# One attention unit's tail re-split over three engines, in a kernel with its loop written out

## What was changed

The loop over turns is written out in full. The second group of a unit ends as `(x - m)(1 + k s) + m`: ScalarE makes `1 + k s` in place after the sigmoid, VectorE multiplies it by `x - m` as before, and a subtraction of `-m` takes the place of the pass that multiplied by k and added x. The first group ends as before. The columns are halved a third time, from four to two rows, on GpSimd, and TensorE takes two column matmuls in place of four. The channel normalization moves from ScalarE to GpSimd, all but its first two operations, which read PSUM and now stand ahead of the spatial gate. The diff without declarations and waits at the start:

```diff
@@ -171,14 +174,8 @@
 
         def turns(eng, body):
 
-            first, last = 1, (UNITS - 4) // PER
-            for t in range(1 - XS, first * PER):
-                body(t, t % PER, t // PER)
-            with eng.Fori(first, last) as turn:
-                for q in range(PER):
-                    body(turn * PER + q, q, turn)
-            for t in range(last * PER, UNITS + 1):
-                body(t, t % PER, t // PER)
+            for t in range(1 - XS, UNITS + 1):
+                body(t, t % XS, t // XS)
 
         def loads(k, q, d):
 
...
@@ -289,12 +287,40 @@
                                         gate_hr[:, d, j].unsqueeze(2).to_broadcast([P, NB, W]),
                                         ALU.mult).then_inc(gp_done, 1)
 
+            def fold_columns(u):
+
+                pool.wait_ge(fold4_done, u + 1)
+                if later(u, 1):
+                    pool.wait_ge(pos_mm, u)
+                nc.gpsimd.tensor_tensor(fold2[:], fold4[:, :, 0:2], fold4[:, :, 2:4], ALU.add).then_inc(fold2_done, 1)
+
+            def channel_variance(u, s):
+
+                pool.wait_ge(ch_in, 2 * u + 2)
+                if later(u, 1):
+                    pool.wait_ge(ch_norm, u)
+                nc.gpsimd.tensor_tensor(ch[:, 1], ch[:, 0], ch[:, 0], ALU.subtract).then_inc(ch_var, 1)
+                pool.wait_ge(ch_var, 3 * u + 1)
+                nc.gpsimd.tensor_tensor(ch[:, 2], ch[:, 1], ch[:, 1], ALU.mult).then_inc(ch_var, 1)
+                pool.wait_ge(ch_var, 3 * u + 2)
+                if later(u, 1):
+                    pool.wait_ge(rstd_done, u)
+                nc.gpsimd.tensor_tensor(var_e[:, (s + 1) % 2, 2:4], ch[:, 2], consts[:, 4:6],
+                                        ALU.add).then_inc(ch_var, 1)
+
+            def channel_norm(u, s):
+
+                pool.wait_ge(rstd_done, u + 2)
+                if later(u, 1):
+                    pool.wait_ge(cgate_done, u)
+                nc.gpsimd.tensor_tensor(ch[:, 3], ch[:, 1], rstd[:, (s + 1) % XS, 2:4], ALU.mult).then_inc(ch_norm, 1)
+
             def rstd_power(u, s):
 
                 if real(u):
                     pool.wait_ge(var_done, u + 1)
                 if real(u - 1):
-                    pool.wait_ge(ch_var, 6 * (u - 1) + 6)
+                    pool.wait_ge(ch_var, 3 * (u - 1) + 3)
                 if later(u, XS):
                     pool.wait_ge(final, 2 * (u - XS) + 2)
                 first = 0 if real(u) else 2
...
@@ -312,6 +338,8 @@
                 a, sa = t + 1, (q + 1) % XS
                 b, sb_ = t - 1, (q - 1) % XS
                 c, sc = t + 2, (q + 2) % XS
+                if real(t):
+                    channel_norm(t, q)
                 if real(a):
                     scaled_row_gate(a, sa)
                     gate_products(a, sa, 0)
...
@@ -319,8 +347,12 @@
                     end_factor(t, q)
                 if real(a):
                     gate_products(a, sa, 1)
+                if real(c):
+                    fold_columns(c)
                 if real(b):
                     rstd2_power(b, sb_, 0)
+                if real(a):
+                    channel_variance(a, sa)
                 if real(b):
                     rstd2_power(b, sb_, 1)
                 if real(c) or real(a):
...
@@ -415,6 +447,14 @@
                 nc.scalar.activation(flat, flat, ACT.Sigmoid, scale=scale2[:, g:g + 1],
                                      bias=bias2[:, g:g + 1]).then_inc(sig2, 1)
 
+            def gate_plus_one(u, s, j):
+
+                flat = sp_buf[:, 2 * (s % 2) + j].rearrange("p b w -> p (b w)")
+                act.wait_ge(sig2, 2 * u + j + 1)
+                act.wait_ge(kfac_done, u + 1)
+                nc.scalar.activation(flat, flat, ACT.Identity, scale=kfac[:, s, j:j + 1],
+                                     bias=consts[:, 8:9]).then_inc(one_plus, 1)
+
             def square1(u, s, j, come):
 
                 if j == 0:
...
@@ -440,33 +480,18 @@
                     nc.scalar.activation(gate_w[:, d, j], pos[:, j, NB:NB + W], ACT.Sigmoid,
                                          scale=rstd[:, s, j:j + 1], bias=b_pos[:, 1:2]).then_inc(gates_done, 1)
 
-            def channel_variance(u, s):
+            def channel_in(u, s):
 
                 act.wait_ge(ch_mm, u + 1)
                 if later(u, 1):
-                    act.wait_ge(cgate_done, u)
+                    act.wait_ge(ch_var, 3 * u)
                 for j in range(2):
                     nc.scalar.activation(ch[:, 0, j:j + 1], cw_ps[:, j:j + 1], ACT.Identity,
-                                         scale=rstd[:, s, j:j + 1], bias=V["b_cc"]).then_inc(ch_var, 1)
-                for j in range(2):
-                    act.wait_ge(ch_var, 6 * u + j + 1)
-                    nc.scalar.activation(ch[:, 1, j:j + 1], ch[:, 0, j:j + 1], ACT.Identity, scale=-1.0,
-                                         bias=ch[:, 0, j:j + 1]).then_inc(ch_var, 1)
-                act.wait_ge(ch_var, 6 * u + 4)
-                nc.scalar.activation(ch[:, 2], ch[:, 1], ACT.Square).then_inc(ch_var, 1)
-                act.wait_ge(ch_var, 6 * u + 5)
-                if later(u, 1):
-                    act.wait_ge(rstd_done, u)
-                nc.scalar.activation(var_e[:, (s + 1) % 2, 2:4], ch[:, 2], ACT.Identity,
-                                     bias=consts[:, 4:5]).then_inc(ch_var, 1)
+                                         scale=rstd[:, s, j:j + 1], bias=V["b_cc"]).then_inc(ch_in, 1)
 
             def channel_gate(u, s):
 
-                act.wait_ge(rstd_done, u + 2)
-                for j in range(2):
-                    nc.scalar.activation(ch[:, 3, j:j + 1], ch[:, 1, j:j + 1], ACT.Copy,
-                                         scale=rstd[:, (s + 1) % XS, 2 + j:3 + j]).then_inc(ch_norm, 1)
-                act.wait_ge(ch_norm, 2 * u + 2)
+                act.wait_ge(ch_norm, u + 1)
                 if later(u, 2):
                     act.wait_ge(kfac_done, u - 1)
                 nc.scalar.activation(cgate[:, s % 2], ch[:, 3], ACT.Sigmoid, scale=V["gn1_w"],
...
@@ -500,14 +525,14 @@
                 load(v, vs, come, (2, 6))
                 if real(t):
                     evacuate(t, q, 2)
+                if real(a):
+                    channel_in(a, sa)
                 if real(b):
                     spatial_gate(b, sb_, 0)
                 load(v, vs, come, (3, 7))
                 if real(t):
                     evacuate(t, q, 3)
                     evacuate(t, q, 4)
-                if real(a):
-                    channel_variance(a, sa)
                 if real(t):
                     evacuate(t, q, 5)
                 if real(b):
...
@@ -516,6 +541,7 @@
                     square2(t, q, 0)
                 if real(b):
                     spatial_gate(b, sb_, 1)
+                    gate_plus_one(b, sb_, 1)
                 if real(t):
                     evacuate(t, q, 6)
 
...
@@ -576,6 +602,8 @@
                 n = 2 * u + j
                 flat = sp_buf[:, g].rearrange("p b w -> p (b w)")
                 dve.wait_ge(sig2, n + 1)
+                if j == 1:
+                    dve.wait_ge(one_plus, u + 1)
                 nc.vector.scalar_tensor_tensor(flat, xt[:, s, j].rearrange("p b w -> p (b w)"), negm[:, s, j:j + 1],
                                                flat, ALU.add, ALU.mult).then_inc(fin_a, 1)
 
...
@@ -590,6 +618,13 @@
                                                xt[:, s, j].rearrange("p b w -> p (b w)"),
                                                ALU.mult, ALU.add).then_inc(final, 1)
 
+            def add_mean(u, s, j):
+
+                g = 2 * (s % 2) + j
+                flat = sp_buf[:, g].rearrange("p b w -> p (b w)")
+                dve.wait_ge(fin_a, 2 * u + j + 1)
+                nc.vector.tensor_scalar(flat, flat, negm[:, s, j:j + 1], None, ALU.subtract).then_inc(final, 1)
+
             def fold_columns(u, s):
 
                 if later(u, 1):
...
@@ -597,7 +632,7 @@
                 nc.vector.tensor_tensor(fold8[:], xt[:, s, :, 0:8], xt[:, s, :, 8:16], ALU.add).then_inc(fold8_done, 1)
                 dve.wait_ge(fold8_done, u + 1)
                 if later(u, 1):
-                    dve.wait_ge(pos_mm, u)
+                    dve.wait_ge(fold2_done, u)
                 nc.vector.tensor_tensor(fold4[:], fold8[:, :, 0:4], fold8[:, :, 4:8], ALU.add).then_inc(fold4_done, 1)
 
             def row_sums(u, s, come):
...
@@ -689,7 +724,7 @@
                     fold_columns(e, se)
                 if real(b):
                     gate_x(b, sb_, 1)
-                    add_x(b, sb_, 1)
+                    add_mean(b, sb_, 1)
 
             turns(dve, body)
 
...
@@ -759,15 +794,15 @@
                 def positions():
                     if real(c):
                         pe.wait_ge(sums_done, c + 1)
-                        pe.wait_ge(fold4_done, c + 1)
+                        pe.wait_ge(fold2_done, c + 1)
                         pe.wait_ge(negm_done, c + 1)
```

(20 more changed lines are left out.)

## The program it belongs to

```python
x_hat = _gn(x)                       # mean m, variance v of each group
gap, gmp = mean(gx, (h, w)), max(gx, (h, w))
channel_weight = sigmoid(gn1(conv1x1([gap, gmp], w_cc, b_cc)))
xh, xw = split(conv1x1([mean(gx, w), mean(gx, h)], w_s1, b_s1))
pos_h, pos_w = sigmoid(conv1x1(xh, w_ph)), sigmoid(conv1x1(xw, w_pw))
sx = conv3x3(gx * pos_h * pos_w, w_s3) + b_s3
spatial_weight = sigmoid(gn2(sx))    # mean and variance of each channel
out = x + gx * (channel_weight * spatial_weight)
```

## Where the time went without the edit

| what | before |
|---|---|
| median of three timed runs | 3525.88 us (3524.71 to 3526.2) |
| the profiled execution's own time | 3526.81 us |
| its span in the profile | 3524.7 us |
| busy: TensorE, VectorE, ScalarE, GpSimd | 95%, 97%, 84%, 57% |
| mean granted TensorE clock | 0.989 of full speed |
| HBM traffic | 152 GB/s over the span |

### Its profile

The page is one execution under the profiler, slowest core; times in us unless marked ns, Lnnn a source line. Parts: engine busy times, 40 slices in busy tenths (PEclk is TensorE's granted clock), DMA queues, the critical chain, the costliest instruction groups (busy, mean ns, idle before and its releaser), DMA issues.

```text
span 3524.7 us, 138640 instructions
## 1 busy us (share of the span) xinstructions
PE 3343.9 (95%) x52244; PEld 1601.2 (45%) x52244; DVE 3421.2 (97%) x1997; ACT 2968.4 (84%) x6274; POOL 1993.6 (57%) x907
## 2 busy tenths in 40 slices
PE   2999999999999999999999999999999999999996
PEld 1444444444444444444444444444444444444443
DVE  8899999999999999999999999999999999999995
ACT  2888888888888888888888888888888888888886
POOL 2566555655555565555566556556555655665562
PEclk9999999999999999999999999999999999999998
DMA  5466666666666667666666666666666666666654
GB/s 127 114 149 159 162 161 154 163 165 151 160 165 158 156 163 166 150 160 166 155 158 164 163 151 163 164 153 160 165 159 153 163 165 151 160 164 159 158 133 97
DMA packets 1115266, 547.03 MB, mean 155 GB/s; under 512 B 65712, under 2 KB 1114544, under 8 KB 1114544
## 3 DMA queue, kind: packets, MB, share of 16 engines
q1 hardware_dynamic: 836016, 403.05, 51.1%
q10 hardware_dynamic: 278528, 134.28, 13.8%
HBM read 268.63 MB, written 268.44 MB: 152 GB/s over the span
## 4 chain that ended last, share of the span: by engine, by line
DVE 33%; PE 29%; issue 22%; SPq 4%; ACT 3%; ACTq 3%; POOL 2%; DMA 2%; DVEq 0%; POOLq 0%
PE conv_ps L712 24%; DVE mx L624 8%; DVE sp_buf L579 7%; DVE sums L609 7%; DVE gated L664 4%; PE pos_ps L712 4%; SPq L240 4%; DVE fold L597 3%; ACTq L350 2%; DMA out<-sp_buf 2%; DVE sp_buf L589 2%; ACT sp_buf L361 2%; POOL rstd L301 1%; PE cw_ps L712 1%; POOL rstd L268 1%
## 5 line engine op out<-in xcount | busy, mean ns | idle before, releaser
L712 PE MATMUL conv_ps<-gated,W_conv 64*32 64x512 f32 x49152 | 2828.8, 593 | 56.4 <-ACT sp_buf L361 37.5
L712 PEld LDWEIGHTS conv_ps<-gated,W_conv 64*32 64x32 f32 x49152 | 1145.3, 106 | 1551.8 <-issue 1503.3
L287 POOL TENSOR_TENSOR gated<-gate_w,gate_hr 128x2048 f32<-128x2048 f32 x256 | 1175.1, 4590 | 20.2 <-POOL gate_hr L276 17.4
L361 ACT ACTIVATE sp_buf<-conv_ps,weights 128x512 f32<-128x512 f32 x1024 | 692.5, 677 | 207.5 <-DMA out<-sp_buf 120.4
L268 POOL TENSOR_TENSOR rstd<-var_e,consts 128x1 f32<-128x1 f32 x256 | 302.1, 1180 | 932.1 <-ACT var_e L398 932.1
L579 DVE SCALAR_TENSOR_TENSOR sp_buf<-xt,negm,sp_buf 128x2048 f32<-128x2048 f32 x256 | 600.3, 2345 | 30.1 <-ACT sp_buf L415 30.1
L589 DVE SCALAR_TENSOR_TENSOR sp_buf<-sp_buf,kfac,xt 128x2048 f32<-128x2048 f32 x256 | 602.1, 2352 | 9.0
L664 DVE SCALAR_TENSOR_TENSOR gated<-xt,negm,gated 128x2048 f32<-128x2048 f32 x256 | 591.2, 2351 | 14.2 <-POOL gated L287 14.2
L609 DVE TENSOR_REDUCE sums<-xt 128x32 f32<-128x4096 f32 x128 | 564.7, 4412 | 0.0
L624 DVE TENSOR_REDUCE mx<-xt 128x2 f32<-128x4096 f32 x128 | 564.3, 4408 | 0.0
L301 POOL TENSOR_TENSOR rstd<-var_e,consts 128x4 f32<-128x4 f32 x129 | 369.4, 2864 | 335.9 <-DVE var_e L651 335.9
(11 more groups left out here) (80 smaller groups left out, 1704.7 us busy)
## 6 DMA issues: line engine op xcount, KB each, us to landing
out<-sp_buf SPq DMA_DIRECT2D x2048, 128.0 KB, 2.5
xt<-in_x SPq DMA_DIRECT2D x1024, 128.0 KB, 3.4
xt<-in_x ACTq DMA_DIRECT2D x1024, 128.0 KB, 3.5
weights<-in_by_channel SPq DMA_DIRECT2D x1, 116.5 KB, 2.1
S_chan<-in_same_channel SPq DMA_DIRECT2D x1, 64.0 KB, 1.9
masks<-in_row_masks SPq DMA_DIRECT2D x1, 12.0 KB, 1.7
```

The lines of the kernel that those rows point to most:

```text
L287: nc.gpsimd.tensor_tensor(gated[:, d, j, 1:1 + NB, 1:1 + W], gate_w[:, d, j].unsqueeze(1).to_broadcast([P, NB, W]), gate_hr[:, d, j].unsqu ...
L361: nc.scalar.activation(sp_buf[:, g, k * BB:(k + 1) * BB], conv_ps[:, k], ACT.Identity, bias=V["b_s3"], accum_out=sums2).then_inc(evac, 1)
L712: return nc.tensor.matmul(ps, lhsT, rhs, start=start, stop=stop)
```

## Forecast, written ahead of the run

VectorE, busy for 97% of the span, was taken as the bound: 142 us saved by its shorter pass plus a few us for the loop's turns, less 25 us given back, made 3400 us likeliest, range 3360 to 3470.

## Measured

Run time went down by 3.8%.

The changed kernel takes 3393.03 us, median of four runs (3391.47 to 3394.08), against 3525.78 us before on the same chip: a ratio of 0.9623, 95% interval 0.961 to 0.9636. That is 133 us less.

The account below looks back on a forecast made before the run.

Parts of the forecast that it names:

- VectorE bounds the loop, and one pass less long shortens it by as much: VectorE, 97% busy: second group's last pass falls from 2.35 to 1.2 us, 1.13 us less per unit.
- the 142 of the sum: VectorE's shorter last pass of the second group: 142 us saved over some 126 steady units.
- The loop's turns are worth a few us, added to the pass: Turns of the loop, written out in the change: a few us saved on top of the pass's 142 us.
- 0.2 us a unit given back: ScalarE's new pass ends near 1818.5, VectorE needs it at 1819.02: some 0.2 us per unit lost, 25 us.
- the loop's term: The saving of a few us expected from the loop's turns.
- TensorE loses a microsecond a unit, so it need not take over: TensorE, 95% busy, loses half of a 2.0 us stretch of column matmuls per unit, so need not become the bound.
- ScalarE can pay for the new pass because it drops small channel operations: ScalarE pays 2.1 us for the new pass, drops six small channel operations and idles 1.74 us before the gates.
- The way to the other side: ScalarE's added pass misses its room, evictions and TensorE run late, units 0.3 us longer, near 3560 us; slower 0.07.

## Afterwards

### Why the prediction was right, and where it was not

The prediction was 3400 us in a range of 3360 to 3470, and the kernel takes 3393.0. The main cause of the gain is two parts of the change together: VectorE's shorter last pass for the second group, and the loop written out. Without either of them little or nothing is left of the gain, and the two alone bring nearly all of it. With the long pass put back and everything else kept, the kernel took 3528.2 us (ratio to before 1.0007). With the short pass alone, in the loop, it took 3495.5 us. With the short pass and the loop written out, and no other part of the change, it took 3397.4 us.

- **VectorE bounds the loop, and one pass less long shortens it by as much.** Right. VectorE's busy time fell by 133.0 us and the time by 133 us, and a unit went from 26.68 to 25.60 us. The pass was expected at 1.2 us, the lower end of the range from 1.23 to 2.35 that the rows gave, and is 1.287 us; 136 us are saved and not the 142 of the sum. The Trainium skill, "VectorE: DVE Perf Modes", section on the perf-mode tier table, gives fp32 `tensor_scalar` from SBUF twice the rate and 1227 ns for 2048 elements. The trace nearly agrees with the rate (1287 ns against 2352 for the two-tensor pass, 1.8 times) and has a time 5% longer than the page's.
- **The loop's turns are worth a few us, added to the pass.** This is the step that failed, although the total came out. With the loop put back in the changed kernel the time was 3552.1 us: slower than the kernel before, and 159 us above the change. A few us is right only as long as the pass is long. In the kernel before, TensorE stood still for 2.2 to 2.9 us at each of the loop's 18 turns, and it cost VectorE 0.5 us a turn (three units of 27.00, 26.76 and 26.79 us against 26.69), because TensorE's own work of 25.7 us a unit left 1.0 us of spare time in a unit of 26.7, 6 us a turn. With VectorE at 25.6 us a unit the spare time is gone, and a turn costs 5.4 us: 98 us in 18 turns, by the short pass in the loop (3495.5 us) and written out (3397.4 us). TensorE loses about as much: on average 2.7 us at the gap, 1.1 behind it, where its granted clock was 0.50 for a while at 12 of the 18 turns, and 1.6 in short waits, mostly for ScalarE's evictions. Where the two column matmuls had been taken out as well the gap was 5.5 to 6.4 us, the clock fell at every turn, and a turn cost 8.8 us. The pass and the loop's turns can't be priced apart and added: with the loop gone the pass is worth its full length, with the loop kept it is worth 31 us. The sum came out because the change has both parts.
- **0.2 us a unit given back, because ScalarE's new pass leaves only half a microsecond of room.** The room was read rightly: the new pass ends at 1796.77, the pass behind it starts at 1797.25. Nothing was given back: from 500 to 3000 us VectorE waited for the new pass twice, 1.4 us in all. These 25 us that weren't lost outweigh the 6 us by which the pass fell short, the 4 us by which the loop's term did (9 us make up the sum; some 5 are left of the 141.6 us saved from the first to the last row sums) and the 6 us by which the stretch behind them grew (122.1 to 128.2 us), and the time came out 7 us under the forecast. So part of the closeness is luck: 25 us off one way, 16 the other.
- **TensorE loses a microsecond a unit, so it need not take over.** It lost 0.9 us, and that is just what keeps it from taking over: with the four column matmuls kept and the loop written out TensorE was busy without a gap (2500.00 us of 2500) and most units took 25.66 us, its own work, against 25.61. So little hardly shows in the time: that kernel took 3393.5 us.
- **ScalarE can pay for the new pass because it drops small channel operations.** It can pay without that too: with the channel norm kept on ScalarE and the loop written out, it was busy for 2433.79 us of 2500 and the kernel took 3397.4 us.

The way to the other side that the prediction named, evictions and TensorE running late in turn and units 0.3 us longer than now, is close to what happens in the loop. With the short pass put into the kernel before and the loop kept, VectorE waited 51 times for ScalarE's new pass between 500 and 3000 us, 72.5 us in all; with the loop written out as well it never did for more than 0.15 us. With the loop put back in the changed kernel it waited 8.6 us for the sigmoid and the new pass over the six units behind one turn, about what TensorE had lost there (6.1 us at the gap and 2.2 behind it, on average). So the lateness starts at TensorE's gap and not at the missing room. Why VectorE gets the whole delay, when TensorE's work of 24.9 us a unit leaves 0.7 us a unit to catch up, was not taken apart.

### What to carry to other kernels

A stall that an engine takes at each turn of a loop is free only as long as another engine leaves it spare time; when the bound is shortened, price the turn by what the engine that stalls loses, not by what the bound loses now. Before counting a saving on the busiest engine, add up the work of the next ones per turn, stalls included: here 6 x 25.7 us of TensorE, 2.7 at the gap and 1.1 behind it at the lower clock, 158.0 us, stood against 6 x 25.6 = 153.6 us of VectorE. A part of a change that brings nothing in a kernel without another part (the written-out loop and the rest, with the long pass: 3528.2 us against 3526.2) can still be what lets that other part pay.

### What was not expected of the hardware

TensorE stands still at a taken loop turn, 2.2 to 2.9 us in the kernel before, 5.5 to 6.4 us in the changed kernel with the loop put back, and 2.2 to 3.3 us when the two column matmuls a unit were put back there too and GpSimd's third halving taken out. Written out, with 125,024 instructions in place of 138,640 executed, it has no such gap. The Trainium skill, "Runtime: NRT & Kernel Launch", section Instruction fetch mechanics, says that instructions are fetched in order ahead of time, and that a taken branch to a block that isn't held must wait for it to be fetched. The gaps at the turns and their absence without a loop agree with that. The profile's instruction queue q8 does too: at each turn with a short gap one block of 16 KB arrives around the start of the gap, at each with a long one a second block starts 2.6 to 3.6 us into it, and TensorE goes on 1.4 to 2.1 us after the last has arrived. So the long gap looks like two fetches in a row. That q8 feeds TensorE is read from these times alone, and why the shorter program needs the second block, no run here shows.

The gap has a price behind it. After a gap of 5.5 to 6.4 us TensorE's granted clock was 0.50 for a while at all 18 turns, and it lost another 2.2 us a turn by it; after the gaps of 2.2 to 2.9 us this happened at 10 of the 18 turns of the kernel before, and it lost 1.0 us a turn on average.

GpSimd's gate product (128x2048) slows down beside some VectorE passes. Rows of the timeline after, VectorE and GpSimd:

```profile
1774.03 1.29 DVE L626 TENSOR_SCALAR sp_buf<-sp_buf,negm 128x2048 f32<-128x2048 f32 x1
1774.17 4.62 POOL L285 TENSOR_TENSOR gated<-gate_w,gate_hr 128x2048 f32<-128x2048 f32 x1
1775.23 4.41 DVE L644 TENSOR_REDUCE sums<-xt 128x32 f32<-128x4096 f32 x1
...
1778.90 3.61 POOL L285 TENSOR_TENSOR gated<-gate_w,gate_hr 128x2048 f32<-128x2048 f32 x1
```

Beside reductions alone it takes 3.61 us. The first one shares 1.1 us with the new one-tensor pass and takes 1.0 us longer; in the kernel before it shared 2.1 us with the two-tensor pass that stood there and took 5.60 us, 2.0 us longer. So GpSimd stood still for about as long as such a pass ran beside it, and it did so beside the faster one-tensor pass too. The Trainium skill, "GPSIMD Engine Reference", section Key points, says that GpSimd shares its ways into SBUF with VectorE and contends with VectorE instructions that run in a 2-port mode or read two inputs from SBUF; the two-tensor pass reads two, and the times agree. That the one-tensor pass ran in such a mode no run here shows directly. The two-tensor pass kept its length (2.35 us) beside it.
